# The second layer of a graph network: 16-bit source compares, types one-hot from broadcast types, and another border between the layers

### What does this kernel compute?

```python
h = relu(layernorm(x));  x = x + gat(h, src, dst)            # layer 0: softmax over the edges of a node
h = relu(layernorm(x))                                       # layer 1:
W_rel = einsum('rb,bdf->rdf', w_comp, weight)                # 32 relations out of 8 bases
agg = segment_sum(h[src] * edge_weight, edge_type * N + dst)
x = x + relu(einsum('rnd,rdf->nf', agg, W_rel) + h_bias + h @ loop_weight)
```

### Which lines change?

Vector now makes all five chunks of `ohx`, one compare of two 16-bit tensors for each: Scalar writes for every chunk the source less the chunk's first node as int16 (`srcx`), and `block_at` is a fixed int16 tensor that holds the block offsets. SyncE broadcasts the types of eight tiles into `typb`, and Scalar makes the transposed one-hot of the types from it; Vector's compare, TensorE's transposes and Scalar's copy go. Vector loads the windows' places for `agg1` one by one among its other work instead of four in a row. At the border the clearing of `big` is cut into parts that Vector does in layer 0's last turns and a short rest after them, the two late blocks are finished together and stored with one DMA, and the first `places1` is made ahead. The last two blocks' products and outputs stand inside the branch of the loop instead of behind it.

```diff
-BY_SCALAR = (1, 3)
-BY_VECTOR = (0, 2, 4)
...
+        block_at = proj[:, 0:CW // 2].bitcast(i16).rearrange("p (b e) -> p b e", b=CB)
...
-        ohe = dstb[:, 1, :, :].bitcast(f32).rearrange("p k (t r) -> p (k t) r", r=R)
+        typb = typ_f[:, 0:4 * P].bitcast(i32).rearrange("p (s k e) -> p s k e", s=2, k=2)
...
-        srch = zl[:, :, :].rearrange("p b h -> p (b h)")[:, 0:P].bitcast(i16).rearrange("p (s e) -> p s e", s=2)
+        srcx = [flat[:, 0:CW // 2].bitcast(i16).rearrange("p (c e) -> p c e", c=NC)
+                for flat in (zl[:, :, :].rearrange("p b h -> p (b h)"), selfs[:, :, :, :].rearrange("p k b h -> p (k b h)"))]
...
-                for p in LATE:
-                    store_b(p, True)
+                sp.wait_ge(s_hc, NB + NC)
+                sp.dma_start(table1[LATE[0] * P:NP, :].rearrange("(b p) f -> p b f", p=P),
+                             h1T[:, LATE[0] * P:NP].rearrange("p (b f) -> p b f", b=2)).then_inc(s_tab1, 16)
...
                 if gi > 1:
                     sp.wait_ge(s_srch, gi - 1)
                 sp.dma_start(srcb[:, s % 2, :], src_r[at(gi * G + PICK, 1), :].to_broadcast([P, P])).then_inc(got_r[s % 2], 16)
+                if gi > 1:
+                    sp.wait_ge(s_oeT, gi - 1)
+                for k in range(2):
+                    tile = gi * G + k * 4
+                    sp.dma_start(typb[:, s % 2, k, :], typ_r[tile:tile + 4, :].unsqueeze(1).to_broadcast([4, R, P])
+                                 ).then_inc(got_t[s % 2], 16)
...
             with pool.If(general < 1):
                 for gi in range(NS):
                     sparse(gi)
-            pool.wait_ge(s_l0, 1)
-            pool.wait_ge(s_win, 1)
-            nc.gpsimd.memset(big[:, 0:2 * NP], 0.0).then_inc(s_zrest, 1)
-            pool.wait_ge(s_tab1, 16 * NB)
-            with pool.If(general < 1):
+                pool.wait_ge(s_l0, 1)
+                pool.wait_ge(s_tab1, 16 * (NB - 1))
                 groups(gathers1)
...
-            def transposed(gi, ready, done):
-                act.wait_ge(ready, gi + 1)
-                nc.scalar.copy(ohT[:].rearrange("p s e -> p (s e)"), bank(0, 2 * P)).then_inc(done, 1)
...
-                    act.wait_ge(s_xo, (gi - 1) * len(BY_VECTOR))
-                nc.scalar.copy(srch[:, s % 2, :], srcb[:, s % 2, :]).then_inc(s_srch, 1)
-
-            def picks(gi, s):
-
-                for n, c in enumerate(BY_SCALAR):
-
-                    if c >= OHS:
-                        act.wait_ge(s_xm, gi * NC + c - OHS + 1)
-                    elif gi:
-                        act.wait_ge(s_xm, gi * NC - NC + c + OHS + 1)
-                    for j in range(CB):
-                        b = c * CB + j
-                        last = nc.scalar.activation(ohx[:, c % OHS, j, :], srch[:, s % 2, :], ACT.Square, scale=-1.0,
-                                                    bias=node_f[:, b:b + 1])
-                    last.then_inc(s_xs, 1)
-                    act.wait_ge(s_xs, gi * len(BY_SCALAR) + n + 1)
-                    nc.scalar.activation(ohx[:, c % OHS], ohx[:, c % OHS], ACT.Relu, scale=-1.0,
-                                         bias=1.0).then_inc(s_xoa, 1)
+                    act.wait_ge(s_xo, gi * NC - NC)
+                for c in range(NC):
+                    last = nc.scalar.activation(srcx[s % 2][:, c, :], srcb[:, s % 2, :], ACT.Identity, scale=-1.0,
+                                                bias=node_f[:, c * CB:c * CB + 1])
+                last.then_inc(s_srch, 1)
+
+            def types1(gi):
+                act.wait_ge(got_t[gi % 2], 32 * (gi // 2 + 1))
+                if gi:
+                    act.wait_ge(s_cop, gi)
+                for k in range(2):
+                    last = nc.scalar.activation(ohT[:, k, :], typb[:, gi % 2, k, :], ACT.Square, scale=-1.0, bias=row_f[:])
+                last.then_inc(s_typ2, 1)
+                act.wait_ge(s_typ2, gi + 1)
+                nc.scalar.activation(ohT[:], ohT[:], ACT.Relu, scale=-1.0, bias=1.0).then_inc(s_oeT, 1)
 
             def relational(gi, s, nth):
                 if exists(gi + 1):
-                    act.wait_ge(s_srch, gi + 2)
-                    transposed(gi + 1, s_oep, s_oeT)
-                    picks(gi + 1, (s + 1) % SL)
+                    types1(gi + 1)
                 if exists(gi + 2):
                     sources(gi + 2, s, nth * 2 + s // 2)
 
             with act.If(general < 1):
-                load_root().then_inc(s_win, 1)
+                root(IN_LOOP + NC + 1, slice(0, 2))
+                act.wait_ge(s_nmr, IN_LOOP + 3)
+                for k, n in enumerate(LATE):
+                    nc.scalar.activation(h1T[:, n * P:n * P + P], xs[:, n * P:n * P + P], ACT.Relu, bias=nmr[:, k:k + 1],
+                                         scale=rinv[:, k:k + 1]).then_inc(s_hc, 1)
                 for p in LATE:
-                    root_b(p)
-                    normalise_b(p, True)
                     turned_b(p, True)
                     looped_b(p)
-                act.wait_ge(s_tab1, 16 * NB)
...
+            DONE = LATE[0] - 1
+            CLEARED = {DENSE_END + 1: (0, NP), DENSE_END + 2: (NP, 2 * NP), DENSE_END + 3: (RINGAT, RHSAT),
+                       DENSE_END + 4: (RHSAT, DSOAT), NS - 5: (DSOAT, MISC), NS - 4: (HWAT, HWAT + DONE * ROW0),
+                       NS - 3: (AGG, AGG - AGG_LO + DONE * P), NS - 2: (PLANE, PLANE + DONE * P)}
+            LAST_CLEARED = ((AGG - AGG_LO + DONE * P, PLANE), (PLANE + DONE * P, HWAT), (HWAT + DONE * ROW0, RINGAT),
+                            (MISC, B * NP))
+
+            def clear(lo, hi):
+                nc.vector.memset(big[:, lo:hi], 0.0).then_inc(s_zero, 1)
+
+            def late_outputs():
+
+                late = slice(LATE[0], NB)
+                rows = work[:, GW0:GW0 + 2 * ROWF]
+                rows4 = rows.rearrange("p (k h c) -> p k h c", k=2, h=H)
+                done = IN_LOOP * 5
+                nc.vector.tensor_tensor(out=rows4, in0=hw4[:, late], in1=pself[:, late, :].unsqueeze(3).to_broadcast([P, 2, H, HF]),
+                                        op=ALU.mult).then_inc(s_vm, 1)
...
+                statistics(IN_LOOP + NC, LATE[0], 2, 0)
+                scales(IN_LOOP + 2, slice(0, 2))
...
+                    if t == NS - 1:
+                        add0(t - 1)
...
-                    if t == NS - 2:
-                        nc.vector.memset(big[:, RINGAT:B * NP], 0.0).then_inc(s_zero, 1)
+                    if t in CLEARED:
+                        clear(*CLEARED[t])
                 add0(NS - 1)
-                dve.wait_ge(s_a0, 4 * NS)
+                late_outputs()
+                places1(0)
+                for lo, hi in LAST_CLEARED:
+                    clear(lo, hi)
+                nc.vector.memset(mark[:, 0:1], 0.0).then_inc(s_l0, 1)
+                dve.wait_ge(s_zero, len(CLEARED) + len(LAST_CLEARED))
...
-            def types1(gi):
-
-                nc.vector.tensor_tensor(
-                    out=ohe, in0=typ_f[:, gi * G:gi * G + G].unsqueeze(2).to_broadcast([P, G, R]),
-                    in1=iota[:].unsqueeze(1).to_broadcast([P, G, R]), op=ALU.is_equal).then_inc(s_oe, 1)
...
-                    for j in range(CB):
-                        b = c * CB + j
-                        last = nc.vector.tensor_scalar(out=ohx[:, c % OHS, j, :], in0=srch[:, s % 2, :],
-                                                       scalar1=node_f[:, b:b + 1], scalar2=None, op0=ALU.is_equal)
-                    last.then_inc(s_xo, 1)
+                    nc.vector.tensor_tensor(out=ohx[:, c % OHS],
+                                            in0=srcx[s % 2][:, c, :].unsqueeze(1).to_broadcast([P, CB, P]),
+                                            in1=block_at, op=ALU.is_equal).then_inc(s_xo, 1)
...
+            n1 = [[]]
+
             def relational(gi, s, nth):
                 after = (s + 1) % SL
                 if exists(gi + 1):
-                    types1(gi + 1)
-                    picks(gi + 1, after, BY_VECTOR[:1])
+                    picks(gi + 1, after, range(1))
                     places1(gi + 1)
-                    picks(gi + 1, after, BY_VECTOR[1:2])
+                    picks(gi + 1, after, range(1, OHS))
                 if gi:
-                    add1(gi - 1, (s - 1) % SL)
+                    n1[0].append(window1(gi - 1, 3))
+                    add1(gi - 1, (s - 1) % SL, n1[0])
+                n1[0] = []
                 if exists(gi + 1):
-                    picks(gi + 1, after, BY_VECTOR[2:])
+                    picks(gi + 1, after, range(OHS, NC))
+                    n1[0].append(window1(gi, 0))
                     select1(gi + 1, 1 - s % 2)
+                    n1[0].append(window1(gi, 1))
+                    n1[0].append(window1(gi, 2))
                     picked(gi + 1, after)
 
             nc.vector.memset(mark[:, 3:4], 0.0).then_inc(s_fv, 1)
@@ -1417,15 +1457,7 @@
...
-            with dve.If(general < 1):
-                types1(0)
```

(156 more changed lines are left out.)

30 lines of the change are left out of this document (11 added, 19 removed).

### What does the profiler show before the change?

How to read it: one execution, slowest core, us unless ns; L and a number is a source line. 1 busy time by engine, 2 the same in 40 slices (tenths; PEclk the granted TensorE clock), 3 DMA queues, 4 the chain that set the end, 5 groups by cost and what they waited for, 6 DMA issues and landing times.

```text
span 1786.5 us, 30273 instructions
## 1 busy us (share of the span) xinstructions
PE 1335.7 (75%) x8222; PEld 798.7 (45%) x8222; DVE 1314.7 (74%) x4059; ACT 780.7 (44%) x2180; POOL 1247.2 (70%) x1277
## 2 busy tenths in 40 slices
PE   4276778778788888543777777788777787777876
PEld 3123233333333323422555555555555565555655
DVE  7578898999897988456676666666666666666664
ACT  3378333333211212213555555555555545555453
POOL 3377777777777777756777776777767777777761
PEclk8668888988887999555999999999999999999999
DMA  3322332333333333321222222222222222222220
GB/s 104 77 68 68 71 74 72 74 74 72 72 75 72 73 76 74 74 52 41 58 61 60 58 58 61 61 61 59 59 60 61 60 58 59 61 60 60 58 58 18
DMA packets 117580, 115.04 MB, mean 64 GB/s; under 512 B 53531, under 2 KB 96027, under 8 KB 117404
## 3 DMA queue, kind: packets, MB, share of 16 engines
q0 software_dynamic: 40192, 86.90, 19.9%
q1 hardware_dynamic: 76780, 26.07, 5.8%
q10 hardware_dynamic: 432, 0.07, 0.0%
HBM read 107.68 MB, written 5.22 MB: 63 GB/s over the span
## 4 chain that ended last, share of the span: by engine, by line
ACT 26%; PE 24%; issue 1%; DVE 1%; DVEq 0%; ACTq 0%; DMA 0%; SPq 0%
ACT work L881 16%; PE ps L1707 10%; PE ps L1721 10%; ACT work L885 8%; PE ps L1731 2%; ACT ohT L750 2%; PE ps L1685 1%; DVEq L1349 0%; DVE work L1336 0%; DVE big L1356 0%; DVE keep L1416 0%; DVE ps L1408 0%; ACTq L749 0%; DVE work L1408 0%; DMA out<-work 0%
## 5 line engine op out<-in xcount | busy, mean ns | idle before, releaser
L650 POOL DMA_INDIRECT work<-table,src_i x706 | 672.0, 952 | 260.3 <-issue 189.5
L641 POOL DMA_INDIRECT work<-table,src_i x550 | 554.7, 1008 | 211.9 <-issue 167.4
L1707 PE MATMUL ps<-keep,work 128*128 128x384 bf16 x2525 | 464.3, 328 | 189.8 <-ACT work L885 179.0
L1707 PEld LDWEIGHTS ps<-keep,work 128*128 128x128 bf16 x2525 | 225.5, 98 | 381.3 <-ACT work L885 228.7
L1581 PE MATMUL ps<-big 128*17 128x512 f32 x800 | 283.5, 676 | 65.3 <-DVE big L1138 60.8
L881 ACT ACTIVATE work<-zl,node_f 128x128 bf16<-128x128 int16 x1010 | 315.2, 389 | 0.7 <-PE ps L1707 0.4
L1336 DVE TENSOR_SCALAR work<-zl,node_f 128x128 bf16<-128x128 int16 x1515 | 285.0, 278 | 33.3 <-PE ps L1707 33.3
L1138 DVE SCALAR_TENSOR_TENSOR big<-ps,big 128x512 f32<-128x512 f32 x400 | 272.3, 739 | 2.6 <-PE ps L1569 1.1
L1356 DVE TENSOR_TENSOR big<-big,ps 128x128 f32 x404 | 116.5, 288 | 202.1 <-issue 158.3
L750 ACT COPY ohT<-ps 128x256 f32<-128x256 f32 x101 | 37.6, 372 | 416.4 <-PE ps L1685 416.4
L1721 PE MATMUL ps<-work 128*128 128x128 f32 x1616 | 196.7, 275 | 0.0
(11 more groups left out here) (181 smaller groups left out, 1410.9 us busy)
## 6 DMA issues: line engine op xcount, KB each, us to landing
work<-table,src_i POOLq DMA_INDIRECT x1256, 2.5
dstb<-dst_r SPq DMA_DIRECT2D x138, 64.0 KB
w_sb<-vtab SPq DMA_DIRECT2D x552, 1.0 KB
dstb<-src_r SPq DMA_DIRECT2D x101, 64.0 KB, 3.0
table<-big SPq DMA_DIRECT2D x5, 360.0 KB, 3.8
table<-keep SPq DMA_DIRECT2D x25, 64.0 KB
out<-work SPq DMA_DIRECT2D x25, 64.0 KB, 1.6
big<-dst_t SPq DMA_DIRECT2D x2, 404.0 KB
```

The lines of the kernel that those rows point to most:

```text
L641: nc.gpsimd.indirect_dma_start(out=g0[:, gi % SL, t, :], out_offset=None, in_=table0, in_offset=bass.IndirectOffsetOnAxis(ap=src_i[:, tile ...
L650: nc.gpsimd.indirect_dma_start(out=g1[:, s, t, :], out_offset=None, in_=table1, in_offset=bass.IndirectOffsetOnAxis(ap=src_i[:, gi * G + t ...
L1707: last = mm(cols((6 + s % 2) * 512, 3 * D), ohx[:, c % OHS, j, :], split[:, b].rearrange("p k c -> p (k c)"), start=(b == 0), stop=(b == N ...
```

### How long did it take before?

| | |
|---|---|
| time before, median of 3 runs | 1786.75 us (1786.35 to 1789.9) |
| profiled execution, its own time | 1788.28 us |
| its span | 1786.5 us |
| PE, DVE, ACT, POOL busy | 75%, 74%, 44%, 70% |
| mean granted TensorE clock | 0.902 |
| granted clock in 860 to 1700 us / 790 to 840 us | 1.00 / 0.50 |
| chain that ended last | ACT 26%, PE 24% of the span |

### Did it help?

Run time went down by 3.2%.

| | before | after |
|---|---|---|
| time, median | 1788.33 us (1786.35 to 1792.01, 4 runs) | 1732.0 us (1729.32 to 1733.19, 4 runs) |
| ratio | | 0.9681, 95% interval 0.9659 to 0.9702 |
| span of the profiled execution | 1786.5 us | 1727.6 us |
| mean granted TensorE clock | 0.902 | 0.872 |
| PE, DVE, ACT, POOL busy | 75%, 74%, 44%, 70% | 77%, 72%, 32%, 73% |

What follows compares the result with a forecast made beforehand. The prediction took GpSimd's gathers to set the pace after the change: 809 us to the first gather + 888 for gathers + 12 for slowing + 2 for the last landing + 14 for the end = 1725 us, 1706 to 1765 in 8 of 10 cases.

Steps and rivals of the forecast that it cites:

- Before, TensorE waits for Scalar's one-hots and GpSimd stands just behind.: Layer 1 before: of TensorE's 163.6 us idle before the picking matmuls, 153.6 end with Scalar's Relu; GpSimd just behind.
- Afterwards GpSimd's 706 gathers set the pace, 888 us and 12 for Vector's two-tensor reads.: Layer 1 after: 706 gathers need 888 us, slowed somewhat by Vector's two-tensor reads, for which 12 us are added.
- The 12 us: Layer 1's gathers: time added to GpSimd's 888 us because Vector's two-tensor reads slow it somewhat.
- A 16-bit compare of 640 elements takes half of the 32-bit operation's 0.82 us, 2 us a group.: Vector in layer 1: five compares take 2 us a group, leaving Vector near 7.5 us with its register loads.
- The way to the other side: Vector's 16-bit compares at 32-bit speed, 4.1 us a group: Vector needs 9.6 us a group, about 1805 us; slower 0.06.
- Border: gathers start at 809 us.: Border before layer 1: most clearing leaves the path, late blocks go together; gathers start about 809 instead of 820.2 us.
- Last landing 2 us.: End of layer 1: 2 us added to the sum for the last gather's landing.
- The end takes 14 us in place of 18, since half of the 7.67 us idle stretch before the late products goes.: From last sum's start to span's end: 14 us stay of 18, as half the idle stretch was leaving the branch.
- Taking the one-hots off Scalar and the transposes off TensorE together frees the chain.: Layer 1: neither engine bounds any more; TensorE's busy time is near 7 us a group against GpSimd's 8.8.
- the sum: Whole kernel: the forecast time added up as 809 + 888 + 12 + 2 + 14 = 1725 us.

### Why was the prediction right, and what it did not see?

The measured 1732.0 us lies within the forecast of 1725 us (1706 to 1765). By its steps:

- *Before, TensorE waits for Scalar's one-hots and GpSimd stands just behind.* Right. With six gathers in place of seven in each group the kernel before took as long as ever (ratio 1.0005, interval 0.9992 to 1.0018), though its gathers had waited only 66.4 us for sums.
- *Afterwards GpSimd's 706 gathers set the pace, 888 us and 12 for Vector's two-tensor reads.* Right: 901.0 us from the first gather to the end of the last, and the same cut to six gathers takes the changed kernel from 1732.0 to 1606.4 us. TensorE and Vector keep up with that faster pace as well. The 12 us had no row behind them, so that the gathers got longer by 12.3 us is luck in the size.
- *A 16-bit compare of 640 elements takes half of the 32-bit operation's 0.82 us, 2 us a group.* Somewhat low: 0.485 us, 2.4 us a group. The length did not matter, since Vector has slack; what such compares do to the gathers did (below). The way to the other side, five compares at 32-bit speed, did not come about. The Trainium skill, "VectorE: DVE Perf Modes", Mode 2×_1P, has two results a cycle where all tensors are 16-bit and read in steps of one. The trace agrees in the direction, and roughly in the size: 0.485 us against the 0.82 us of the 32-bit subtraction with as many elements, 0.59 of it.
- *Border: gathers start at 809 us.* 810.65 us. *Last landing 2 us.* 2.15 us. The changed kernel's last sum started at 1713.8 us where the forecast's terms put it at 1711.
- *The end takes 14 us in place of 18, since half of the 7.67 us idle stretch before the late products goes.* 13.8 us, but not by these parts, so the close hit is luck in part. The idle stretch shrank to 1.75 us, by 5.9 us and not by half; the products took 1.4 us less (5.21 to 3.84), the last sum 1.5 us more (1.95 to 3.42), and what follows the products 1.4 us more.
- *Taking the one-hots off Scalar and the transposes off TensorE together frees the chain.* This is the step that misjudged the cause, though it moved no number of the sum. The two are not needed together. With the types' one-hot alone on its new way, and the sources' one-hots still on Vector and Scalar as before, the kernel took 1718.4 us; with the 16-bit compares alone it took 1734.7 us; with neither, only border, end and window loads, 1770.8 us.

The main cause of the faster time: before, the copy of the transposed types stood in Scalar's queue ahead of its source one-hots, its transposes stood in TensorE's queue behind the group's sum, and TensorE then waited for the one-hots. Of 800 us in the loop Scalar's copy waited 367.2 us for the transposes, and TensorE 153.6 us for Scalar's one-hots. Either half of the change opens that circle, and the pace falls to GpSimd's gathers. Against the kernel with neither half, the types alone are worth 52 us (1770.8 to 1718.4), the compares alone 36 us (to 1734.7), both 39 us (to 1732.0). The remaining 20 us (1790.6, the kernel before timed beside it, to 1770.8) came with the border, the end and the spread window loads. No run separates these, but the trace of the kernel with neither half does in the main: TensorE's first picks start 12.9 us earlier, the stretch behind the last sum is 2.6 us shorter, and the loop between, with the spread window loads, is level within 0.5 us. No run moved the copy alone behind the one-hots; that the circle was its place in the queue, and not the transposes as such, is read from the timelines and from the kernel in which transposes and copy stay but Scalar has no one-hots (1734.7 us).

So the 16-bit compares, once the types have moved, cost 13.6 us in place of gaining any. The number that shows how: the mean gather is 954 ns without them and 972 ns with them, 12.3 us over 706 gathers, all of them on the path. Of the gathers of the changed kernel the 177 that began while such a compare ran took 1034 ns in the mean, the others about 950. (Of the 14.4 us between the two profiled spans, another 2.5 us is an earlier first gather.) The types' broadcasts are not to blame: without these DMAs and with the compares the mean is 976 ns. And four 16-bit compares a group that nobody reads, added to the kernel without them, raise it from 954 to 989 ns and the time from 1718.4 to 1742.6 us.

### What carries over to other kernels?

Where two engines wait for each other and neither is full, look for an instruction that stands in an in-order queue ahead of the work the other one needs, and move that one out; here a copy of 0.37 us, waiting for another engine, held 4.6 us of one-hots back (1.57, 0.74, 1.55 and 0.74). When an engine has just become the limit, price each remaining part of a change by what it does to that engine: offloading Scalar was worth nothing then, and Vector's wider compares had a price. Test a supposed limit by leaving out some of its work in both kernels: 100 gathers fewer gave 125.6 us in the changed kernel and nothing in the kernel before.

### What did the runs show of the hardware?

In these runs an indirect gather of GpSimd got longer when it began while Vector ran an operation with two tensors in SBUF. It hardly did when that operation began later, and not beside an operation whose second tensor lies in PSUM. The end of the changed kernel's loop has all three:

```profile
1700.54 0.95 POOL L659 DMA_INDIRECT work<-table,src_i  x1 [0.30 <-issue]
1701.20 0.89 DVE L1369 TENSOR_TENSOR work<-zl,proj 128x640 bf16<-128x640 int16 x2
1701.79 1.11 POOL L659 DMA_INDIRECT work<-table,src_i  x1 [0.30 <-issue]
1702.02 1.22 DVE L1354 TENSOR_TENSOR work<-oh,ps 128x1024 f32<-128x1024 f32 x1
1703.21 0.94 POOL L659 DMA_INDIRECT work<-table,src_i  x1 [0.30 <-issue]
```

The first gather was 0.66 us old when the 16-bit compares (L1369) began, and took 0.95 us. The second began while they ran, and took 1.11. The third began while the operation that reads PSUM (L1354) ran, and took 0.94. Counted over all 706 gathers of layer 1 in two traces, by number and mean length:

| the gather | changed kernel | kernel with the old source one-hots and four unread compares a group |
|---|---|---|
| began while a 16-bit compare ran | 177, 1034 ns | 127, 1144 ns |
| met a 16-bit compare that began later | 203, 953 ns | 298, 962 ns |
| met none | 326, 950 ns | 281, 948 ns |

In the changed kernel the 213 gathers that began while an operation with a PSUM tensor ran took 948 ns in the mean. So what a two-tensor operation costs depends on when it meets a gather, and not only on how many such operations there are. Vector's own compares did not get longer: in the second kernel they took 0.483 us both beside a gather (381) and apart from one (19).

The Trainium skill, "SBUF — State Buffer", Who interferes with whom, states that a Vector instruction with two SBUF inputs contends with a GpSimd instruction that reads SBUF, and that an earlier probe saw no stall of DMAs by such instructions. Here the gathers do get longer, by 35 ns in the mean of 706 with four more compares a group; the measurement decides. With the single-source compares, 15 a group, the mean was 954 ns, and in the kernel before a clearing of 7.64 us at the border ran beside gathers of 0.94 to 0.95 us.

TensorE's granted clock was 1.00 from 860 to 1700 us before and about 0.93 in that stretch after (0.93 and 0.94 in its two halves), with TensorE waiting for gathers there. The sum's matmuls grew from 275 ns to 314 ns in the mean. It cost nothing while GpSimd set the pace: the gathers waited for no sum. At the end the last sum began after 2.57 us in which TensorE had no work, and took 3.42 us at a mean granted clock of 0.72 around it (1712 to 1718 us), where the last sum of the kernel before took 1.95 us at 1.00. The late products made up for it: they ran at 1.00 (1719 to 1723 us) and took 3.84 us, where before they followed 7.67 us of idle time and took 5.21 us at 0.69 (1776 to 1784 us). Together that is 7.3 us after and 7.2 before.
